# First attention layer of a three-layer block: projections in two halves by query tile, row maxima by key block over four heads, pads and scalings on other engines

### What does this kernel compute?

```python
x = L0_attn_a_x                                   # (2, 1024, 128)
x = x + attn_a(layernorm(x), ...)                 # the change acts here
x = x + ffn(layernorm(x), ...)
x = x + attn_b(layernorm(x), ...)
x = x + ffn(layernorm(x), ...)

def attn_a(x, w_attn, w_proj, lambda_q1, ..., gamma):   # 16 heads, hd = 4, so 32 maps of attention
    q, k, v = jnp.split(x @ w_attn, 3, axis=-1)
    q, k: (B, 32, T, 4); v: (B, 16, T, 8)
    q = q * hd ** (-0.5)
    att = jnp.einsum('bhtd,bhsd->bhts', q, k) * (1.0 / math.sqrt(hd))
    att = softmax(where(causal, att, -inf))
    att = att.reshape(B, H, 2, T, T)
    att = att[:, :, 0] - lambda_full * att[:, :, 1]
    out = jnp.einsum('bhts,bhsd->bhtd', att, v)
    out = out * rsqrt(mean(out * out) + EPS) * gamma * (1.0 - LAMBDA_INIT)
    return out.transpose(0, 2, 1, 3).reshape(B, T, C) @ w_proj
```

### What does the change do?

`phase_a1` works in two halves: statistics, roots, normalization, turning, projections and splits of the first four key blocks, then of the last four. The first spread takes groups 0 and 1 of the first half alone. Only two of the eight loads of `rk_rows` are issued at the start; the other six come after two more sets of spreads, and the first maxima of group 2 wait for all six. Some constants and their exponentials move into `phase_a1`.

A maxima item is now one key block for four heads instead of one head for 384 or 512 keys; the masked block is one item, with the mask over four heads. All four pads of a group are waited for at its first item, and tile 0 gets a joining reduction too. In tile 1 GpSimd makes three of a group's four pads instead of two, ScalarE one instead of two, and GpSimd's are spread over earlier groups; three scalings move from GpSimd to VectorE.

```diff
-CHUNKS = ((0, 2), (2, 4), (4, GROUPS))
-FIRST_ROWS_LOADED = 4
+CHUNKS = ((0, 2), (2, GROUPS))
+FIRST_ROWS_LOADED = 2
...
 # phase_a1, sync
-            for n in range(FIRST_ROWS_LOADED, GROUPS):
-                sp.dma_start(rk[M_ROW:, n], a["rk_rows"]).then_inc(later_rows, 16)
-            sp.wait_ge(k_first.sem, S)
-            spread_part(sp, rk_all, rows_k, TERM_K, 0, 0, keys_spread[0])
+            sp.wait_ge(k_first.sem, 1)
+            spread_part(sp, rk_all, rows_k, TERM_K, 0, 0, FT * P, 0, keys_spread[0])
...
 # phase_a1, vector
+            statistics(0)
+            normalize(0)
+            statistics(1)
+            normalize(1)
+            left_of_keys(0)
+            left_of_queries(0)
+            dve.wait_ge(xnT_psum.sem, 2)
+            nc.vector.tensor_copy(xnT[:, cols(1)], ps_t[:, 1]).then_inc(xnT_second.sem, 1)
+            third_of_keys(0)
+            third_of_queries(0)
+            dve.wait_ge(small_loaded, 16 * 3)
+            constants_before_roots(nc, dve, k, t32, const_step)
+            dve.wait_ge(filled.sem, 3)
+            take_values(0)
+            left_of_keys(1)
+            left_of_queries(1)
+            take_values(1)
+            third_of_keys(1)
+            third_of_queries(1)
...
 # phase_a1, tensor
+            turn(0)
+            keys(0)
+            queries(0)
+            turn(1)
+            vals(0)
+            keys(1)
+            queries(1)
+            vals(1)
...
 # phase_first
+        POOL_PADS = [(p, hh) for p in range(GROUPS, RUNS) for hh in range(3)]
+        PADS_DONE = [0, 0, 0, 1, 2, 3, 4, 6, 9, 12, 15, 18, 21, 24, 24, 24]
...
 # phase_first, gpsimd
-                if g == 2:
-                    nc.gpsimd.tensor_scalar(k["w_proj"][:], k["w_proj"][:], k["gamma8"][:], None, ALU.mult).then_inc(ready.sem, 1)
-                if g == 6:
-                    nc.gpsimd.tensor_scalar(k["wqkv"][:, 0, :], k["wqkv"][:, 0, :], 0.125, None, ALU.mult).then_inc(scaled.sem, 1)
-                p = g + 2
-                if GROUPS <= p < RUNS:
-                    for hh in (0, 1):
-                        pad(p, hh)
+                for p, hh in POOL_PADS[PADS_DONE[g - 1] if g else 0:PADS_DONE[g]]:
+                    pad(p, hh)
...
 # phase_first, sync
+            for part in range(3):
+                spread_part(sp, rk_all, rows_k, TERM_K, part, 1, FT * P, 0, keys_spread[1])
+            for part in range(3):
+                spread_part(sp, rq, rows_q, TERM_Q, part, 1, P, 0, queries_spread[1])
+            for n in range(FIRST_ROWS_LOADED, GROUPS):
+                sp.dma_start(rk[M_ROW:, n], a["rk_rows"]).then_inc(later_rows, 16)
+            for chunk in range(len(CHUNKS)):
                 for part in range(3):
-                    spread_part(sp, rk_all, rows_k, TERM_K, part, chunk, keys_spread[chunk])
+                    spread_part(sp, rk_all, rows_k, TERM_K, part, chunk, FT * P, 1, keys_spread[2 + chunk])
...
 # phase_first, tensor: maximum_scores
                     if g == FIRST_ROWS_LOADED:
                         pe.wait_ge(later_rows, 16 * (GROUPS - FIRST_ROWS_LOADED))
...
-                nc.tensor.matmul(dst[:, 0:512 - P], queries, rk[:, n, hh, at:at + 512 - P], start=True, stop=False, skip_group_check=True)
-                nc.tensor.matmul(dst[:, 512 - P:], k["ident_b"][:], k["mask_q"][:], start=False, stop=False, skip_group_check=True)
+                if u < blocks_of(g) - 1:
+                    nc.tensor.matmul(dst, rq[:, n, t * P:(t + 1) * P], rk[:, n, :, u * P:(u + 1) * P], start=True, stop=True).then_inc(item_psum.sem, 1)
                     return
+                nc.tensor.matmul(dst, k["ident_b"][:], k["mask_q"].unsqueeze(1).broadcast_to([P, 4, P]), start=True, stop=False, skip_group_check=True)
                 for b in range(FT):
                     kb = t * FT + b
-                    last = nc.tensor.matmul(dst[b * OWN_OF_BLOCK:(b + 1) * OWN_OF_BLOCK, 512 - P:],
+                    last = nc.tensor.matmul(dst[b * OWN_OF_BLOCK:(b + 1) * OWN_OF_BLOCK],
                                             rq[0:M_ROW, n, kb * OWN_OF_BLOCK:(kb + 1) * OWN_OF_BLOCK],
-                                            rk[0:M_ROW, n, hh, kb * P:(kb + 1) * P], start=False, stop=True, skip_group_check=True)
+                                            rk[0:M_ROW, n, :, kb * P:(kb + 1) * P], start=False, stop=True, skip_group_check=True)
...
 # phase_first, vector
+                nc.vector.tensor_reduce(blocks_max[:, g % 2, u], item_bank(i).rearrange("p (h c) -> p h c", h=4), X, ALU.max).then_inc(item_taken.sem, 1)
+                if u == blocks_of(g) - 1:
+                    nc.vector.tensor_reduce(negm[:, g % 2], blocks_max[:, g % 2, 0:u + 1].rearrange("p b h -> p h b"), X, ALU.max,
+                                            negate=True).then_inc(joined.sem, 1)
...
+                if now(2):
+                    nc.vector.tensor_scalar(k["wqkv"][:, 0, :], k["wqkv"][:, 0, :], 0.125, None, ALU.mult).then_inc(scaled.sem, 1)
```

More of the change, by code:

```diff
@@ L78, in check @@
         assert self.n == self.per, (self.sem, self.n, self.per)
-STAT_STEPS, ROOT_STEP = 8, 6
 EXP_AND_LN = "natural_log_exp_and_others"
 NORM_SHIFT = 16
[L86 to L112, removed]
@@ L115, in normalize, with spread_part @@
[L115 to L128, removed]
+def spread_part(sp, operand, rows, terms, part, chunk, width, half, spread):
@@ L131, in spread_part @@
     g0, g1 = CHUNKS[chunk]
+    cols = slice(half * width, (half + 1) * width)
     for t, taken in enumerate(terms):
         if taken == part:
-            sp.dma_start(operand[t * GROUP_ROWS:(t + 1) * GROUP_ROWS, g0:g1, :],
-                         rows[g0 * GROUP_ROWS:g1 * GROUP_ROWS, part, :]).then_inc(spread, 16)
-def phase_a1(nc, a, x_all, k, rows_q, rows_k, rq, rk_all, rk, v1, small_loaded, loaded_rows, later_rows, queries_spread, keys_spread):
+            sp.dma_start(operand[t * GROUP_ROWS:(t + 1) * GROUP_ROWS, g0:g1, cols],
+                         rows[g0 * GROUP_ROWS:g1 * GROUP_ROWS, part, cols]).then_inc(spread, 16)
@@ new lines, in constants_before_roots @@
+def constants_before_roots(nc, dve, k, t32, const_step):
+    lams = k["lams"]
+    nc.vector.tensor_tensor(k["tmp"][:, 0:2, :], lams[:, 0:4:2, :], lams[:, 1:4:2, :], ALU.mult).then_inc(const_step.sem, 1)
+    dve.wait_ge(const_step.sem, const_step.next(0))
+    nc.vector.tensor_reduce(lams[:, 2, 0:2], k["tmp"][:, 0:2, :], X, ALU.add).then_inc(const_step.sem, 1)
+    dve.wait_ge(const_step.sem, const_step.next(0))
+    nc.vector.tensor_scalar(t32[:, 4, 0:1], k["temp"][:], CLAMP_MAX, None, ALU.min).then_inc(const_step.sem, 1)
+    dve.wait_ge(const_step.sem, const_step.next(0))
+    nc.vector.tensor_tensor(k["simn"][:], k["sim"][:], k["sim"][:], ALU.mult).then_inc(const_step.sem, 1)
+    dve.wait_ge(const_step.sem, const_step.next(0))
+    nc.vector.tensor_reduce(t32[:, 1, :], k["simn"][:], X, ALU.add).then_inc(const_step.sem, 1)
+    dve.wait_ge(const_step.sem, const_step.next(0))
+    nc.vector.tensor_scalar(t32[:, 3, :], t32[:, 1, :], 1e-24, None, ALU.max).then_inc(const_step.sem, 1)
+    const_step.next(0)
@@ L146, in phase_a1 @@
         xn = sb("xn", [P, NB, D])
-        st = sb("st", [P, 4, NB])
+        mv = sb("mv", [P, NB, 2])
+        root = sb("root", [P, 2, NB])
         bn = sb("bn", [P, NB, 6])
@@ L158, in phase_a1 @@
         filled = sem("filled")
[L159 to L175, removed]
+        stats_done = sem("stats_done")
+        aggregated = sem("aggregated")
+        root_ready = sem("root_ready")
+        xn_ready = sem("xn_ready")
+        xnT_psum = sem("xnT_psum")
+        xnT_first = sem("xnT_first")
+        xnT_second = sem("xnT_second")
+        k_psum = sem("k_psum")
+        q_psum = sem("q_psum")
+        v_psum = sem("v_psum")
+        k_first = sem("k_first")
+        q_first = sem("q_first")
+        v_taken = sem("v_taken")
+        k_left = sem("k_left")
+        k_second = sem("k_second")
+        k_third = sem("k_third")
+        q_left = sem("q_left")
+        q_second = sem("q_second")
+        q_third = sem("q_third")
         block = ctx.enter_context(nc.Block())
@@ L199, in _, with statistics @@
+            spread_part(sp, rk_all, rows_k, TERM_K, 0, 0, FT * P, 0, keys_spread[0])
+            sp.wait_ge(k_second.sem, 1)
+            spread_part(sp, rk_all, rows_k, TERM_K, 1, 0, FT * P, 0, keys_spread[0])
+            sp.wait_ge(k_third.sem, 1)
+            spread_part(sp, rk_all, rows_k, TERM_K, 2, 0, FT * P, 0, keys_spread[0])
         @block.vector
         def _(dve):
-            nc.vector.memset(k["ph"][:], 0.5).then_inc(filled.sem, 1)
+            def statistics(s):
+                dve.wait_ge(x_loaded[s].sem, 16)
+                for t in range(s * FT, (s + 1) * FT):
+                    last = nc.vector.bn_stats(bn[:, t, :], x_keys[:, t, :])
+                last.then_inc(stats_done.sem, 1)
+                dve.wait_ge(stats_done.sem, s + 1)
+                for t in range(s * FT, (s + 1) * FT):
```

(132 more changed lines are left out.)

93 lines of the change are left out of this document (26 added, 67 removed).

### What does the profiler show before the change?

How to read it: one execution, slowest core, us unless ns; L and a number is a source line. 1 busy time by engine, 2 the same in 40 slices (tenths; PEclk the granted TensorE clock), 3 DMA queues, 4 the chain that set the end, 5 groups by cost and what they waited for, 6 DMA issues and landing times.

```text
span 321.8 us, 7276 instructions; the slowest of 8 cores (319.6 to 321.8 us)
## 1 busy us (share of the span) xinstructions
PE 263.2 (82%) x2974; PEld 202.4 (63%) x2974; DVE 266.0 (83%) x377; ACT 165.7 (51%) x295; POOL 208.8 (65%) x163
## 2 busy tenths in 40 slices
PE   0715879779999999848678999998788987989983
PEld 0411456446666655437567868886588976978971
DVE  2536787788999956796999999999999999999912
ACT  1334375556788856246566545436255354265422
POOL 3000232688655510399999999676999999999600
PEclk9985697999999999978999999999999999999995
DMA  6993980000000000000000000000000000000000
GB/s 184 200 173 87 140 283 3 3 5 2 2 4 4 2 2 2 2 0 0 3 0 3 0 0 2 0 2 1 2 0 2 0 2 0 3 0 2 8 0 8
DMA packets 4496, 9.15 MB, mean 28 GB/s; under 512 B 1328, under 2 KB 2512, under 8 KB 4080
## 3 DMA queue, kind: packets, MB, share of 16 engines
q1 hardware_dynamic: 3888, 7.91, 11.4%
q10 hardware_dynamic: 576, 0.79, 1.0%
HBM read 6.57 MB, written 0.13 MB: 21 GB/s over the span
## 4 chain that ended last, share of the span: by engine, by line
DVE 27%; PE 19%; issue 10%; ACT 2%; DVEq 0%; POOL 0%; POOLq 0%
PE ps L1399 15%; DVE b_ev_ring L1258 14%; DVE b_p_ring L1209 11%; PE ps L572 2%; ACT b_p_ring L1352 1%; PE ps L1416 1%; PE ps L573 1%; PE ps L532 0%; DVE s_bn L432 0%; DVE s_g L511 0%; PE ps L467 0%; DVE b_low L618 0%; DVE b_m L617 0%; DVE s_oh L385 0%; ACT s_xnT L462 0%
## 5 line engine op out<-in xcount | busy, mean ns | idle before, releaser
L1300 POOL TENSOR_TENSOR b_p_ring<-b_p_ring,b_m 128x2048 f32<-128x2048 f32 (+7 forms) x48 | 156.3, 3312 | 6.8 <-DVE b_p_ring L1209 6.6
L1352 ACT ACTIVATE b_p_ring<-b_p_ring 128x2048 f32<-128x2048 f32 (+7 forms) x48 | 66.3, 1411 | 44.7 <-POOL b_p_ring L1300 44.7
L1399 PE MATMUL ps<-k_first,b_ev_ring 128*128 128x128 f32 (+3 forms) x576 | 71.5, 274 | 10.4 <-DVE b_ev_ring L1258 10.1
L1209 DVE TENSOR_TENSOR b_p_ring<-ps,b_key 128x2048 f32<-128x2048 f32 (+7 forms) x48 | 79.4, 1659 | 0.7 <-PEq L629 0.7
L1258 DVE TENSOR_TENSOR b_ev_ring<-b_p_ring,ps 128x2048 f32<-128x2048 f32 (+7 forms) x48 | 78.9, 1654 | 0.6 <-ACT b_p_ring L1352 0.6
L1399 PE MATMUL ps<-k_first,b_p_ring 128*128 128x128 f32 (+3 forms) x576 | 73.3, 278 | 6.2 <-ACT b_p_ring L1352 6.2
L1399 PEld LDWEIGHTS ps<-k_first,b_ev_ring 128*128 128x128 f32 (+3 forms) x576 | 62.1, 135 | 15.3 <-DVE b_ev_ring L1258 13.9
L1399 PEld LDWEIGHTS ps<-k_first,b_p_ring 128*128 128x128 f32 (+3 forms) x576 | 63.9, 138 | 10.1 <-ACT b_p_ring L1352 7.2
L988 ACT ACTIVATE a_ex<-ps 128x512 f32<-128x512 f32 (+1 forms) x96 | 44.9, 487 | 31.2 <-PE ps L845 23.7
L1005 DVE TENSOR_REDUCE a_halves_max<-ps 128x1 f32<-128x512 f32 x64 | 41.1, 683 | 4.6 <-PE ps L798 1.9
L726 POOL CAST a_mrows<-a_negm 128x4 bf16<-128x4 f32 x48 | 9.0, 187 | 49.4 <-DVE a_negm L1003 27.4
(11 more groups left out here) (162 smaller groups left out, 250.9 us busy)
## 6 DMA issues: line engine op xcount, KB each, us to landing
rk<-in_rk_rows SPq DMA_DIRECT2D x8, 256.0 KB, 12.2
k_wqkv<-in_wqkv SPq DMA_DIRECT2D x1, 2048.0 KB, 9.1
rk_all<-rows_k SPq DMA_DIRECT2D x12, 64.0 KB, 4.3
rk_all<-rows_k SPq DMA_DIRECT2D x6, 128.0 KB, 4.6
a_x_keys<-in_x_keys SPq DMA_DIRECT2D x2, 256.0 KB, 5.7
k_wo<-in_wo SPq DMA_DIRECT2D x1, 512.0 KB, 9.3
k_small<-in_small ACTq DMA_DIRECT2D x1, 419.5 KB, 7.4
k_halves<-in_halves SPq DMA_DIRECT2D x1, 352.0 KB, 11.0
```

Source lines behind the costliest of these rows:

```text
L1209: nc.vector.tensor_tensor(chunk(p_ring, c), over_rows(ps[:, Q_BANK], c), over_queries(key[:, buf, j0:j0 + ROWS, :], c), ALU.mult).then_inc ...
L1300: nc.gpsimd.tensor_tensor(pc, pc, over_rows(m[:, half].rearrange("p i h -> p (i h)"), c), ALU.subtract).then_inc(shifted.sem, 1)
L1352: nc.scalar.activation(pc, pc, ACT.Exp).then_inc(exp_done.sem, 1)
L1399: last = nc.tensor.matmul(ps[0:width, bank, b // IB * P:(b // IB + 1) * P], rows[:, r, b:hi].rearrange("p i h -> p (i h)"), k["ident"][:], ...
```

### How fast was the old version?

| | |
|---|---|
| time, median of 2 runs | 323.73 us (323.44 to 324.03) |
| the profiled execution, and its span on the slowest core | 323.62 us, 321.8 us |
| share of the span | PE 82%, DVE 83%, POOL 65%, ACT 51% |
| 10 to 20 us: busy PE, DVE, ACT, POOL; granted clock; DMA | 7.14, 5.33, 4.03, 0.00; 1.00; 195 GB/s |
| 20 to 30 us | 2.73, 3.14, 4.37, 0.20; 0.57; 108 GB/s |
| 30 to 40 us | 8.52, 7.99, 3.20, 1.92; 0.58; 133 GB/s |
| 50 to 60 us | 9.89, 8.28, 7.42, 2.87; 0.90; 3 GB/s |
| 60 to 70 us | 7.24, 7.02, 4.37, 9.12; 1.00; 2 GB/s |
| 90 to 100 us | 9.61, 9.11, 8.41, 5.68; 1.00; 3 GB/s |
| 60.04 us: scaling of the queries' weights, POOL L748, 128x1024 f32 | 2.77 us |
| 63.16 us: two pads of one group, POOL L736, 96x512 bf16 | 3.10 us |
| DMA of `rk_rows`, 256 KB each, 8 of them | 12.2 us from issue to landing (median) |

### What happened to the run time?

The edit cost 4.7% of the run time.

| | before | after |
|---|---|---|
| time, median | 323.59 us (10 runs, 323.09 to 324.98) | 339.24 us (11 runs, 336.38 to 340.66) |
| ratio, 95% interval | | 1.0473 (1.0442 to 1.0504) |
| the profiled execution, and its span | 323.62 us, 321.8 us | 338.57 us, 336.6 us |
| first instruction of the second phase that bounds it (DVE, adding into `b_p_ring`) | 132.87 us | 146.95 us |

The kernel became 15.65 us slower. In the two profiled executions 14.1 of the 14.8 us between the spans are there before the second phase begins, so nearly all of it lies in the two phases that the change touches.

The account below looks back on a forecast made before the run. It took transfers to bound the first groups and TensorE to be nearly full from 50 us, save GpSimd at 60 to 70 us. Terms -3.5 + 3.4 + 1.8 gave 1.7 us faster: 321.8 us, range 315.5 to 326.5.

Parts of the forecast that it names:

- The early start with the late loads: First phase and group 2: five microseconds won at the start are lost waiting for six late loads, 3.5 us net loss.
- The maxima by key block: TensorE's maxima: four bubbles per group of tile 1 become one, 2.4 us, plus 1 us in tile 0; 3.4 us won.
- The moves away from GpSimd: Hole at 60 to 70 us: 2.5 us won without scaling and with pads spread, 0.7 us back on VectorE; 1.8 us.
- the earlier start: Group 0: first phase ends at about 21 us, so its maxima begin near 22 us instead of 27.18.
- the time of the issue: Six late loads: twelve spreads take 7.4 us to issue, so the loads are issued from about 28.4 us.
- 1 for the clock: Wait ahead of group 2: TensorE idles at the low clock level, which may cost another 1 us.
- the landing: Six late loads: 1.5 MB at 190 GB/s is 8 us, with 2 us of latency, so landed near 38 us.
- The prediction's way to the other side: Late loads land at 42 us or more, contending with spreads behind them; several groups at half clock after, giving 327 us.

### Why was the prediction wrong?

The prediction was 321.8 us, 1.8 us faster; the kernel took 339.24 us, 15.65 us slower than the 323.59 us of before.

Four parts of the sum failed. The early start with the late loads was put at 3.5 us lost and cost 7.0 us in the changed kernel and 9.75 us in the kernel before. The maxima by key block were put at 3.4 us won and won nothing. The moves away from GpSimd were put at 1.8 us won, but the order of GpSimd's work cost 3.8 us. And the wait for four pads at once, worth 6.2 us, had no term at all.

**The main cause is the order of the DMAs.** Six of the eight 256 KB loads of the mask rows are issued only from 28.82 us on, behind twelve small spreads, and the first maxima of group 2 wait for all six. TensorE stands idle for 8.76 to 11.64 us, by core, with VectorE and ScalarE nearly empty. With this reordering alone put into the kernel before, it took 333.90 us against 324.15, 9.75 us more (the loads were issued 2.6 us later there than in the changed kernel); with it alone taken out of the changed kernel, that fell from 339.24 to 332.24 us. The prediction named this mechanism, the earlier start (forecast near 22 us, measured 22.34) and the time of the issue (28.4, measured 28.82). The step that failed is the size of this term, "five microseconds won, 2 to 3 more lost, 1 for the clock", 3.5 us net. Two things in it can be told apart. The first is the landing, put at 38 us: on the slowest core the maxima that wait for it began at 41.67 us. The rate was right there, 190 GB/s forecast and 189 measured from 30 to 40 us; but over these 10 us that is 1.89 MB, where the six loads are 1.57 MB. The spreads issued ahead and behind share the queue, and the forecast counted the loads alone. The second is what follows the landing. On cores 1, 3, 5 and 7 those maxima began at 37.14 to 37.80 us, as forecast, and yet the spans there are 331.4 to 334.2 us against 319.7 to 321.8 before, so the late landing alone does not carry the loss. On three of these cores and on core 4 the granted clock from 45 to 70 us was 0.80 to 0.86, and 1.00 with the loads issued early. The prediction had 1 us for the clock; how much of the 7.0 us it made was not separated. The prediction's way to the other side had the landing of the slowest core right (42 us or more), and half clock after it, and priced both at 327 us.

**A wait that was not seen.** A maxima item now covers four heads, so the first item of a group waits for all four pads; before, each head waited for its own. In tile 0 VectorE made the last of them behind its own last maxima of the group ahead, so TensorE stood for 0.86 us at 51.87, 63.61 and 67.87 us, and its granted clock was at 0.50 from 54 to 59 us. With these pads one block earlier, and nothing else, the changed kernel took 333.06 us, 6.2 us less; on the mean of the eight cores about 4 us of that came in tile 0 and 2.1 us between groups 9 and 11. The prediction counted instructions and elements of the new items, and not what the new item has to wait for.

**GpSimd.** Forecast: 2.5 us won by the scaling that leaves GpSimd, 0.7 us lost on VectorE. The first part came about to 1.7 us: the splits of groups 6 and 7 lie 5.80 us apart instead of 7.52. But GpSimd has three pads of 1.56 us a group instead of two, and at group 9 it waited 2.10 us for VectorE's scaling with the pads of group 11 behind that; TensorE stood for 1.10 and 2.66 us, and the splits of groups 9 to 11 lie 19.47 us apart instead of 13.61. With the pads ahead of that wait the kernel took 335.42 us, 3.8 us less. The prediction read GpSimd's load as an average and not the order in its queue.

**The maxima.** Forecast: 3.4 us won, since four switches of the array from full width to tiles become one per group. Nothing was won, because the number of switches stayed at four a group. The values that follow also run in tiles: before, the maxima had already paid for the switch (0.06 us from the tiled part to the values), now it is paid ahead of the values (0.31 us, where a full-width matmul follows after 0.22 us). Sum per group of tile 1, from starts in the traces: before 4 x (0.21 + 0.16 + 0.15 + 0.06) = 2.3 us; after 7 x 0.22 + 3 x 0.09 + 0.31 + 0.23 = 2.35 us. The Trainium skill, TensorEngine Tiling (Array Packing), Key Properties, says that changing the tiling mode drains TensorE; the traces agree, with about 0.09 us each time.

**The halves** had been given the early start, together with the loads. With the loads early again, the halved first phase starts the groups at 27.25 us, the whole one had done so at 27.18 us. The late loads alone, in the kernel before, start them at 24.35 us, and the halves on top of late loads at 22.34 us. So of the 4.84 us, 2.83 come from the late loads alone and the rest comes only together with them, and none of it can be kept without them.

With all three repairs (loads early, VectorE's pads earlier, GpSimd's pads ahead of its wait) the kernel took 325.48 us against 323.84: 13.8 of 15.65 us are accounted for by three causes. One by one they are 17.0 us. Most of the difference lies between groups 9 and 11, where each repair alone shortens the stretch, 5.8 us in all, and the three together by 2.9 us only; of the 2.9 us that stay lost there, 2.2 go when GpSimd makes two pads a group again instead of three. With the pads and scalings moved back as well the kernel took 326.32 us. What remains of the change, the halves and the maxima by key block, is thus level or slightly slower (1.0070, interval 1.0037 to 1.0103). By place that loss is not in the halves: on the mean of the eight cores this kernel is level with the one before at group 3 and falls 1.7 us behind from there to group 11, where a group's first maxima wait for all four pads and TensorE stood for 3.26 us behind GpSimd's scaling. No run separated it further.

### What carries over to other kernels?

When loads are moved behind other DMAs, add up everything in the same queue up to their landing, the transfers behind them too, and hold that against the first instruction that waits: an earlier start is worth nothing if a later wait for all of the moved bytes ends the stretch. When an item of work is cut along another axis, list what each new item waits for, and place the producers one step ahead of it in every engine's order. A bubble at a switch of mode is not saved if the next instruction has to make the same switch.

### What did the runs show of the hardware that was not expected?

A wait of 1.1 to 2.7 us on TensorE can cost more than its length. The granted clock was 1.00 (2.4 GHz) up to the hole that ends at 94.59 us, 2.66 us long, and 0.50 (1.2 GHz) from 94 to 100 us: a 512-column matmul shows 0.63 us for some 6 us where it had shown 0.38 us. Behind a hole of 1.08 us in another run (with GpSimd's pads earlier, at 84.23 us) the same happened for some 3 us; behind one of 1.10 us at 85.12 us of the changed kernel it did not.

The same multiplication costs very different times on the engines: a pad of 96x512 bf16 took 0.34 us on VectorE, 0.71 us on ScalarE and 1.56 us on GpSimd, the scaling of 128x1024 f32 0.68 us on VectorE and 2.77 us on GpSimd. The Trainium skill, GPSIMD Engine Reference, 4.1 Engine selection, has GpSimd at roughly line rate for operations with one input and about half of VectorE's speed for two; here one-input operations differ by 4.1 and 4.6 times, and the measurement decides.
